# Attention and ternary feed-forward on one core: inputs and result laid out by kernel(), without on-chip transposes of context and weights

## The edit

`kernel()` hands over the context transposed, x in the order in which the tiles are used (and takes the result in that order), Wq, Wk and Wv transposed, the feed-forward weights transposed and in one array, and the mask with the four rows of a quad in four rows. The kernel loads the context straight into `ct`, which has two buffers, once the values of the group before in that buffer are made; ScalarE makes `ct_hi` from it. The transposes of weights, ternary weights and context go, and so does the product that spread the mask, which comes by a load that repeats its rows. Set-up is reordered: the heads go by halves, N is made between the key units, and the sum of N, the means of the feed-forward weights and their ternary form are made in the first period.

```diff
-        HEADS_BY_PARITY = [*range(0, H, 2), *range(1, H, 2)]
+        HEAD_ORDER = [8 * half + 2 * k + par for half in range(2) for par in range(2) for k in range(4)]
         SUM_STEPS, LN1_STEPS, LN2_STEPS, H_STEPS = 4, 5, 12, 10
         V_UNITS = K_UNITS = 8
-        N_BANK = (6, 7, 5, 3)
+        K_BANK, N_BANK = (4, 5, 6, 7), (1, 2, 3, 0)
...
-            sp.dma_start(mask_u8.rearrange("b (n j) -> b n j", j=S),
-                         mask.rearrange("(n b) j -> b n j", b=QB)).then_inc(mask_in, 16)
-            sp.dma_start(causal_sb[:], causal).then_inc(small_in, 16)
-            sp.dma_start(choose_f[:], chooser).then_inc(small_in, 16)
+            for half in range(2):
+                a = slice(4 * half, 4 * half + 4)
+                sp.dma_start(w_t[0][:, a, :], wk[:, a, :]).then_inc(wqk_in[half], 16)
+                sp.dma_start(w_t[1][:, a, :], wq[:, a, :]).then_inc(wqk_in[half], 16)
+                if half == 0:
+                    sp.dma_start(ct[0][:], ctx_t[0]).then_inc(ctx_loaded[0], 16)
+            sp.dma_start(x_in[0][:], x[0]).then_inc(x_loaded[0], 16)
+            for b in range(QB):
+                sp.dma_start(mask_u8[b * R:(b + 1) * R, :], mask[b:b + 1, :].broadcast_to([R, QUADS * S])).then_inc(mask_in, 16)
+            sp.dma_start(causal_sb[:], causal).then_inc(mask_in, 16)
             sp.dma_start(id_sb[:], ident).then_inc(id_in, 16)
-            for w, src in enumerate((wk, wq, wv)):
-                sp.dma_start(w_raw[w], src).then_inc(wqkv_in[w], 16)
-
-            def load_x(dst, g, done):
...
+            sp.dma_start(w_t[2], wv).then_inc(wvo_in, 16)
+            sp.dma_start(wo_sb, wo).then_inc(wvo_in, 16)
+            sp.dma_start(ct[1][:], ctx_t[1]).then_inc(ctx_loaded[1], 16)
+            sp.dma_start(x_in[1][:], x[1]).then_inc(x_loaded[1], 16)
+            for w in range(3):
+                sp.dma_start(tern[w], ffn_w[:, w, :]).then_inc(ffn_in, 16)
             sp.dma_start(bo_sb[:], bo.rearrange("(o d) -> o d", o=1).broadcast_to([P, D])).then_inc(bo_in, 16)
-            load_x(x_res[0], 0, xres_loaded[0])
-            load_x(x_in[1], 1, x_loaded[1])
-            sp.dma_start(ctx_in[1][:], ctx_g[1]).then_inc(ctx_loaded[1], 16)
-
-            def load_inputs(g):
+            sp.dma_start(x_res[0][:], x[0]).then_inc(xres_loaded[0], 16)
+
+            def load_x(g):
 
                 sp.wait_ge(xn_ready, GP * (g - 2) + GP)
-                load_x(x_in[g % 2], g, x_loaded[g % 2])
-                sp.wait_ge(ctxt_ready, g - 1)
-                sp.dma_start(ctx_in[g % 2][:], ctx_g[g]).then_inc(ctx_loaded[g % 2], 16)
-
...
+                sp.dma_start(x_in[g % 2][:], x[g]).then_inc(x_loaded[g % 2], 16)
+
+            def load_ctx(g):
+
+                sp.wait_ge(latesum_done, g - 1)
+                sp.wait_ge(v_ready, V_UNITS * 2 * (g - 1))
+                sp.dma_start(ct[g % 2][:], ctx_t[g]).then_inc(ctx_loaded[g % 2], 16)
+
+            def store(n):
+                g, cols = n // 2, slice(2 * (n % 2), 2 * (n % 2) + 2)
+                sp.wait_ge(x2_done, 2 * n + 2)
+                sp.dma_start(out[g][:, cols, :], x1[g % 2][:, cols, :]).then_inc(stored[g % 2], 16)
+
+            load_x(2)
             for n in PERIODS:
                 g, r = n // 2, n % 2
                 if live(n, 2):
                         sp.dma_start_transpose(hid_t[:, c, :, :], hid_b[:, c, :]).then_inc(ht_moved, 16)
                 if makes_k(n) and r == 1:
                     sp.wait_ge(x1_done, 2 * g)
-                    load_x(x_res[(g + 1) % 2], g + 1, xres_loaded[(g + 1) % 2])
+                    sp.dma_start(x_res[(g + 1) % 2][:], x[g + 1]).then_inc(xres_loaded[(g + 1) % 2], 16)
                 if live(n) and r == 1 and g + 3 < GROUPS:
-                    load_inputs(g + 3)
+                    load_x(g + 3)
+                if live(n) and r == 1 and g + 2 < GROUPS:
+                    load_ctx(g + 2)
                 if live(n, 2):
-                    for c in range(2):
-                        store(2 * (n - 2) + c)
+                    store(n - 2)
             for i in range(2):
-                sp.wait_ge(stored[i], 16 * GP * (GROUPS // 2))
+                sp.wait_ge(stored[i], 16 * 2 * (GROUPS // 2))
...
-            pe.wait_ge(mask_step, 2)
-            for k in range(4):
-                mm(banks[k], choose[:], mask_bf[:, k * BANK:(k + 1) * BANK],
-                   start=True, stop=True).then_inc(maskrow_ready, 1)
...
             def transpose_x(par, dst):
 
                 for k in range(GP):
                     t = nc.tensor.transpose(dst[:, k * P:(k + 1) * P], xn[par][:, k, :], id_sb[:])
                 t.then_inc(xnt_ready, 1)
 
-            def transpose_weights(w):
-
-                pe.wait_ge(wqkv_in[w], 16)
-                for half in range(2):
...
+            for half in range(2):
+                pe.wait_ge(wqk_in[half], 32)
+                for k in range(4):
+                    for par in range(2):
+                        r = slice(DH * par, DH * par + DH)
+                        t = mm(banks[2 * half + par][:, k * P:(k + 1) * P], w_t[0][r, 4 * half + k, :],
+                               w_t[1][r, 4 * half + k, :], start=True, stop=True)
+                        if k == 3:
+                            t.then_inc(m_ready, 1)
 
             def k_unit(h, par, dst):
 
                 t.then_inc(v_ready, 1)
 
 
+            def make_n(half):
+                pe.wait_ge(wvo_in, 32)
+                for k in range(4):
+                    for par in range(2):
+                        r, a = slice(DH * par, DH * par + DH), 2 * k + half
+                        t = mm(banks[N_BANK[2 * half + par]][:, k * P:(k + 1) * P], w_t[2][r, a, :], wo_sb[r, a, :],
+                               start=True, stop=True)
+                        if k == 3:
+                            t.then_inc(n_ready, 1)
+
             pe.wait_ge(ctlo_ready, 1)
-            for n, h in enumerate(HEADS_BY_PARITY):
+            for n, h in enumerate(HEAD_ORDER):
                 if n % 4 == 0:
                     pe.wait_ge(m_lo_done, n // 4 + 1)
-                elif n == 3:
-                    pe.wait_ge(m_lo_done, 2)
-                if n == 4:
-                    pe.wait_ge(wt_evac, 6)
+                if n == 8:
+                    pe.wait_ge(id_in, 16)
                     pe.wait_ge(xn_ready, GP)
-                    transpose_x(0, ps_a)
-                if n == 8:
-
-                    pe.wait_ge(absum_done, 3)
-                    pe.wait_ge(const_set, 3)
-                    mm(ps_low[:, 0:3], ones_sb, f_sum, start=True, stop=True).then_inc(mean_ready, 1)
+                    transpose_x(0, banks[0])
+                if n == 10:
+                    make_n(0)
+                if n == 12:
+                    pe.wait_ge(xnt_evac, 1)
+                    make_n(1)
                 if n >= 4:
                     pe.wait_ge(k_evac, n - 3)
-                k_unit(h, 0, banks[(6, 7, 0, 1)[n % 4]])
-
-            def rest_of_setup():
-
...
+                k_unit(h, 0, banks[K_BANK[n % 4]])
+
+            def sum_n():
                 for a in range(HP):
                     t = mm(ps_a[:, 0:D], w_t[2][:, a, :], wo_sb[:, a, :], start=(a == 0), stop=(a == HP - 1))
                 t.then_inc(nsum_ready, 1)
-                pe.wait_ge(n_done, 1)
-                transpose_ternary(0, ps_g)
-                pe.wait_ge(n_done, 2)
-                transpose_ternary(1, ps_u)
...
+
+            def mean_weights():
+                pe.wait_ge(absum_done, 3)
+                pe.wait_ge(const_set, 3)
+                mm(ps_g[:, 0:3], ones_sb, f_sum, start=True, stop=True).then_inc(mean_ready, 1)
...
-                    pe.wait_ge(ct_evac, n // 2 + 1)
-                if n == 0 and i == 0:
-                    pe.wait_ge(n_done, 4)
+                    pe.wait_ge(ctx_loaded[n // 2 % 2], 16 * (n // 4 + 1))
...
-                    pe.wait_ge(k_evac, H * g + H)
+                    pe.wait_ge(k_evac, H * g + H // 2)
                     pe.wait_ge(xnt_evac, g + 1)
                 if n == 0:
-                    pe.wait_ge(mean_done, 1)
+                    pe.wait_ge(n_done, 4)
                 else:
                     wait_copied(n - 1, fills(n - 1) - 3)
-                for half in range(2):
-                    for r in range(QB):
-                        rows = slice(2 * r0 * P + r * R, 2 * r0 * P + r * R + R)
-                        key = (r0 * QB + r) * S
-                        t = mm(ps_up[r * R:(r + 1) * R, half * BANK:(half + 1) * BANK], xn_t[par][:, rows],
-                               kp[par][:, :, key + half * R:key + half * R + R], start=True, stop=True)
+                part = 2 - r0
+                w = H // part
+                for c in range(part):
+                    if c:
+                        pe.wait_ge(k_evac, H * g + H)
+                    for half in range(2):
+                        for r in range(QB):
```

(190 more changed lines are left out.)

117 lines of the change are left out of this document (13 added, 104 removed).

## The program it belongs to

```python
def layernorm(x, eps=1e-05):
    m = mean(x, axis=-1); v = var(x, axis=-1)
    return (x - m) / sqrt(v + eps)

def xattn(q, ctx, Wq, Wk, Wv, Wo, bo, mask):        # 16 heads of 64
    qh, kh, vh = split_heads(q @ Wq), split_heads(ctx @ Wk), split_heads(ctx @ Wv)
    dots = einsum('bhid,bhjd->bhij', qh, kh) * 64 ** -0.5
    dots = where(mask[:, None, None, :], -FLT_MAX, dots)
    dots = where(triu(ones((n, n)), k=1), -FLT_MAX, dots)
    return merge_heads(softmax(dots) @ vh) @ Wo + bo

def weight_quant(w):                                  # ternary
    scale = 1.0 / clip(mean(abs(w)), 1e-05)
    return clip(round(w * scale), -1, 1) / scale

def act_quant(x):
    scale = 127.0 / clip(max(abs(x), axis=-1), 1e-05)
    return clip(round(x * scale), -128, 127) / scale

def bitlinear(x, w):
    return einsum('bsi,oi->bso', act_quant(x), weight_quant(w))

# x, ctx: (128, 64, 128) float32; mask: (128, 64) bool; Wq, Wk, Wv: (128, 1024); Wo: (1024, 128)
# w_gate, w_up: (512, 128); w_down: (128, 512)
x = x + xattn(layernorm(x), ctx, Wq, Wk, Wv, Wo, bo, mask)
h = layernorm(x)
x = x + bitlinear(silu(bitlinear(h, w_gate)) * bitlinear(h, w_up), w_down)
```

## Baseline

| | |
|---|---|
| time, median of 3 runs | 748.62 us (747.3 to 749.07) |
| the profiled execution, its own time | 748.02 us |
| its span in the trace | 746.2 us |
| PE (TensorE) busy | 712.4 us, 95% |
| PEld (TensorE weight load) busy | 429.1 us, 58% |
| DVE (VectorE) busy | 577.6 us, 77% |
| ACT (ScalarE) busy | 508.8 us, 68% |
| POOL (GpSimd) busy | 325.6 us, 44% |
| share of PE in the chain that ended last | 91% |

### One profiled run, no edit

How to read it: one execution, slowest core, us unless ns; L and a number is a source line. 1 busy time by engine, 2 the same in 40 slices (tenths; PEclk the granted TensorE clock), 3 DMA queues, 4 the chain that set the end, 5 groups by cost and what they waited for, 6 DMA issues and landing times.

```text
span 746.2 us, 19521 instructions
## 1 busy us (share of the span) xinstructions
PE 712.4 (95%) x7770; PEld 429.1 (58%) x7802; DVE 577.6 (77%) x1442; ACT 508.8 (68%) x899; POOL 325.6 (44%) x324
## 2 busy tenths in 40 slices
PE   5999999999999999999999999999999999999862
PEld 4765666565556655555566565556665655566431
DVE  4556787888788888878878787878878887877773
ACT  3666767867676777667776876667678676766551
POOL 1032544455445434553453445445444554444431
PEclk9999999999999999999999999999999999999995
DMA  6201012021211202020121112021120311111111
GB/s 201 77 2 30 16 23 57 16 66 22 58 24 35 53 13 61 22 65 17 38 51 22 51 24 64 18 59 27 26 54 15 66 23 29 24 32 28 23 22 28
DMA packets 71942, 29.50 MB, mean 40 GB/s; under 512 B 36264, under 2 KB 71340, under 8 KB 71852
## 3 DMA queue, kind: packets, MB, share of 16 engines
q1 hardware_dynamic: 71852, 28.25, 16.3%
HBM read 15.66 MB, written 4.19 MB: 27 GB/s over the span
## 4 chain that ended last, share of the span: by engine, by line
PE 91%; issue 3%; DMA 2%; POOL 1%; DVE 1%; SPq 1%; ACT 0%; POOLq 0%; another core or an unknown queue 0%; DVEq 0%
PE ps_up L336 14%; PE ps_up L438 8%; PE ps_kv L336 7%; PE ps_low L336 7%; PE ps_a L458 7%; PE ps_b L533 5%; PE ps_up L328 4%; PE ps_up L329 4%; PE ps_up L330 4%; PE ps_low L446 4%; PE ps_a L462 4%; PE ps_u L520 2%; PE ps_low L330 2%; PE ps_kv L329 2%; PE ps_kv L328 2%
## 5 line engine op out<-in xcount | busy, mean ns | idle before, releaser
L581 ACT ACTIVATE vp<-ps_up 128x512 f32<-128x512 f32 x128 | 74.0, 600 | 135.3 <-PE ps_up L336 135.2
L1001 POOL TENSOR_TENSOR hid_b<-hid,neg_round 128x512 bf16<-128x512 f32 x64 | 65.3, 1041 | 182.1 <-ACT hid L581 182.1
L1016 POOL TENSOR_TENSOR prob_up<-prob_up,row_rec 128x512 f32<-128x512 f32 x64 | 65.9, 1051 | 144.2 <-DVE row_rec L839 144.2
L336 PE MATMUL ps_up<-n_w,ct 128*32 128x512 f32 x1024 | 121.7, 592 | 0.0
L581 ACT ACTIVATE kp<-ps_up 128x512 f32<-128x512 f32 x130 | 77.8, 599 | 21.1 <-PE ps_up L330 11.8
L1004 POOL TENSOR_TENSOR prob_up<-prob_up,row_max 128x1024 f32<-128x1024 f32 x32 | 61.2, 1914 | 65.6 <-DVE row_max L824 65.6
L817 DVE TENSOR_TENSOR prob_up<-ps_up,bias_up 128x1024 f32<-128x1024 f32 x32 | 39.2, 1225 | 55.5 <-PE ps_up L438 55.3
L458 PEld LDWEIGHTS ps_a<-vp,prob_t 128*32 128x32 f32 x2048 | 57.2, 110 | 19.4 <-issue 19.4
L336 PE MATMUL ps_kv<-n_w,ct 128*32 128x512 f32 x512 | 66.7, 592 | 0.0
L336 PE MATMUL ps_low<-n_w,ct 128*32 128x512 f32 x512 | 66.7, 592 | 0.0
L336 PEld LDWEIGHTS ps_up<-n_w,ct 128*32 128x32 f32 x1024 | 32.7, 110 | 57.4 <-issue 57.4
(11 more groups left out here) (195 smaller groups left out, 1616.0 us busy)
## 6 DMA issues: line engine op xcount, KB each, us to landing
x_in<-in_x SPq DMA_DIRECT2D x64, 64.0 KB
ctx_in<-in_ctx SPq DMA_DIRECT2D x16, 256.0 KB, 4.7
x_res<-in_x SPq DMA_DIRECT2D x64, 64.0 KB
out<-x SPq DMA_DIRECT2D x64, 64.0 KB
hid_t<-hid_b SPq DMA_TRANSPOSE x64, 3.1
kp<-in_L_xattn_Wk SPq DMA_DIRECT2D x1, 512.0 KB, 3.6
kp<-in_L_xattn_Wq SPq DMA_DIRECT2D x1, 512.0 KB, 4.5
kp<-in_L_xattn_Wv SPq DMA_DIRECT2D x1, 512.0 KB, 5.3
```

What stands on the lines that cost most here:

```text
L336: t = mm(dst[h4 * R:(h4 + 1) * R, :], ct[par][:, col:col + R], n_w[:, h4 % 2, QB * (h4 // 2):QB * (h4 // 2) + QB, :].rearrange("p a e -> p ...
L581: copy = lambda dst, src, **kw: nc.scalar.activation(dst, src, ACT.Copy, **kw)
L1001: p.tensor_tensor(hid_b[:, c, :], hid[:, c, :], neg_round[:].broadcast_to([P, F]), ALU.add).then_inc(hb_ready, 1)
L1016: p.tensor_tensor(prob_up[:, half, :, :], prob_up[:, half, :, :], rows(row_rec[:, 0, :], H, R), ALU.mult).then_inc(normed, 1)
```

## Timing with the edit

Run time went down by 2.7%.

The changed kernel takes 726.59 us (median of 4 runs, 726.21 to 727.05), the kernel before on the same chips 747.96 us. The ratio is 0.9731, with a 95% interval of 0.9706 to 0.9756: 21.4 us less. The profiled execution took 726.21 us, its span is 724.4 us.

What follows compares the result with a forecast made beforehand. TensorE was taken to bound the steady part, busy 497.2 of 500 us. From 748.6 us, minus 6.2 (periods), minus 12.8 (set-up), plus 2.5 (given back), gave 732.1 us, range 726 to 738.

Steps and rivals of the forecast that it cites:

- The periods: Steady part: one set of four context transposes per group goes, 0.44 us of the chain each, 14 sets, 6.2 us saved.
- No new wait for the context: Periods: the load starts near the middle of a 21.5 us period, is needed at its end; 512 KB landed in 3.6 us.
- The case against: Periods: context load late in each of 14 groups, 1.9 us each, adds 26.6 us, ends at 758.7; chance of slower 0.02.
- Set-up: Before the value units: first product of Wk and Wq 11.1 us sooner, transposes worth 1.7 us gone; together 12.8 us saved.
- Given back: First period: 1.23 us VectorE addition emptying the scores' banks exposed, less cover for softmax, mask and ternary weights; 2.5 us lost.
- The end: End of the kernel, after the last addition: the prediction has no term for it.
- two small pieces that are loaded first: Set-up: first product of Wk and Wq needs only two 256 KB pieces, issued first; starts near 5, not 16.07, 11.1 us sooner.

## Looking back

### Why the prediction was right, and where its sum was off

The forecast was 732.1 us (726 to 738), faster; measured were 726.6 us. The main cause of the 21.4 us is the start of the work: TensorE, which bounds the kernel, begins the key units at 10.54 in place of 22.51 us, and the second quad is reached 14.1 us sooner. Most of that is the order of the set-up queues and not the layout. The kernel before kept its layout and all its transposes in a run where the context was loaded right behind Wk and Wq, VectorE made the low parts ahead of the normalisation of x, the small products went in pairs, and Wv's transposes stood behind the first key units. It took 737.6 us beside 747.9, and had 11.5 of the 14.1 us. The other large part is the transposes of the context in the periods, 6.2 us.

The time lies only 0.6 us inside the range: three terms of the sum were off (set-up, what is given back, the end), and all three errors lie on the same side.

- **The periods (forecast 6.2 us): right.** The step was that TensorE is busy 497 of 500 us there, so that four transposes of 0.44 us per group come off one for one. The 29 periods became 6.27 us shorter. With four idle transposes put back into 14 groups of the changed kernel they took 6.2 us more again, and the kernel 732.1 us.
- **No new wait for the context: right.** Its load waits for the value units of the odd period, and the longest wait of TensorE between 100 and 700 us is 0.8 us, for another thing. The case against, 1.9 us lost in each of 14 groups, did not come.
- **Set-up (forecast 12.8 us): right way, too small by 2.4 us.** The mis-sized term is what lies between the first product of Wk and Wq and the value units. The forecast took it over from the kernel before, less 1.7 us of transposes. The first half of the products did start at 4.7 us. But from there the key units came after 5.8 us and not 6.4: the paired products took 4.2 us of it, and a wait of 1.7 us for the second half of Wq ate most of what the pairs saved. With the start at 4.7 and not 5 the key units were 11.97 us sooner and not 11.1. The products that make N took 2.2 us in two paired stretches and not 3.4. The key units by themselves took 13.4 us and not 13.6.
- **Given back (forecast 2.5 us): 1.1 us.** TensorE waits 0.6 us for VectorE to empty the scores' banks, as forecast in kind. VectorE's addition takes 1.2 us, but the last scores run beside most of it. From the first scores to the value units it is 3.5 us in place of 2.8, and the rest of the first period became 0.4 us longer. The mask and the ternary weights, now later on VectorE, held nothing up that shows.
- **The end (forecast: nothing): 1.3 us.** One store of 128 KB in place of two of 64 KB: from the last addition to the end of the span 2.8 us and not 4.1. With x and the result back in their natural layout the 4.1 us were back. That kernel took 726.1 us all the same, as its weights landed 0.9 us sooner, so the total does not show the gain.
- **What gave the early start.** The forecast put it down to two small pieces that are loaded first. Loads in the old order cost the changed kernel 2.5 us (729.1). The larger obstacle was two queues one behind the other. With only the context's load moved ahead, the kernel before gained 3.6 us (744.8) and no more, because VectorE's queue had the normalisation of x ahead of the low part of M and waited for x until 13.3 us. With VectorE's order changed too it took 741.3. The rest up to 737.6 is from the paired products, the order of the heads that goes with them, and Wv's transposes behind the first key units, which were changed together and are not split further.

By the start of the second quad's scores, in one profile each, the 14.1 us are: 3.5 the context's load, 3.4 VectorE's order, 4.6 pairs and the place of Wv's transposes, 2.6 the layout with what is left of the order. Landings of the same load differ by up to 1.3 us between kernels that load alike, so each of these shares is known to about that much.

### What to carry to other kernels

Before crediting a layout with a faster set-up, try the old layout with the new order of queues: here the order alone had 11.5 of 14.1 us, and it costs no work on the host. When a load is moved ahead, read what the in-order queue of each engine has in front of the work that needs it; the load alone gained 3.6 us, and with the next queue put in order too it was 6.1 us. In a stage where TensorE is busy 99% of the time, one of its operations is worth its time in the chain (0.44 us for four transposes); what ScalarE and the transfers were spared here gave nothing that shows. Not every piece of the chain is a wait of the engine that bounds: VectorE's addition stands there with 1.2 us, and TensorE waited 0.6, as it had other scores to make meanwhile.

### What the runs showed of the hardware

- **TensorE starts slow, and a pause makes it slow again.** In the chain of the changed kernel a product of 512 columns takes 0.43 us up to 14.2 us and 0.23 us from there on. The granted clock reads 1.00 in every microsecond from 3 to 26 us, so this start is seen in the pace only. A later fall is seen in the clock too. With only the context's load moved ahead in the kernel before, its products ran at the fast pace until 14.5 us, TensorE stood still for 3.7 us, and the clock read 0.50 from 16 to 22 us and the products took 0.43 us until 22.4. In the changed kernel with the old order of loads, TensorE stood still for 3.4 us up to 13.5 us, the clock read 0.50 from 14 to 17 us, and the products took 0.43 us until 17.4. So waiting for data early can cost twice. In the kernel before, TensorE waited 3.5 us for the context, up to 13.25 us, the slow pace lasted until 25.4 us, and the 32 products of Wk and Wq took 6.4 us; with the context loaded earlier and the same program on TensorE they took 3.5 us. The Trainium skill, in TensorE: Matmul & The Clock Gate, Part 1, says that the array runs at 1.2 GHz by default and that activity releases it to 2.4 GHz, with 427 and 216 ns from one product of 512 columns to the next. The slow pace here, 0.43 us, agrees with that; the fast one, 0.23 to 0.24 us, is 0.02 us longer than the page's.
- **Products on two halves of the rows run together when they alternate.** Sixteen products of 64 rows and 128 columns took 2.08 us in turns and 3.1 us one half after the other (slow pace), and a stretch of sixteen for N took 1.10 and 1.64 us (fast pace). The Trainium skill says the same in TensorE: Matmul & The Clock Gate, Part 3: small products in different row groups of the array run concurrently. The traces agree, with starts of a pair 0.01 us apart and the next pair 0.21 us later (slow pace).
- **The same loads land at different times.** The second half of Wq, loaded in the same place of the same queue, landed at 7.66, 8.41 and 8.98 us in three kernels. A difference of one microsecond in set-up between two single profiles is not yet an effect.
